# Four chained layers on eight cores: new written orders, pairs of heads per maximum, attention rows loaded by quarters, and products of zeros

## The chip, the cores and the metric

The kernel runs on all 8 cores of one Trainium2 chip. Each core computes two of the sixteen sequences (called 0 and 1 below) from end to end and shares nothing with the others. The time is that of the slowest core, in device microseconds. In the profile PE is TensorE, DVE VectorE, ACT ScalarE, POOL GpSimd and SP SyncE.

## The reference

The input x is 16 sequences of 512 positions by 128 channels. Four layers follow each other, each with its own layer normalizations and a residual:

```python
# 1 gated slot attention: 4 heads, 64 slots, a recurrence over time
hk = hk * ge[:, :, None, :] + k_t[..., :, None] * s_t[..., None, :]
logits = einsum('bhk,bhkm->bhm', q_t * scale, hk); p = softmax(logits)
hv = hv * ge[..., :, None] + s_t[..., :, None] * v_t[..., None, :]
# 2 mixture of experts: 8 experts, two taken per position, and a shared one, hidden size 176
h = silu((x @ w1 + b1) * (x @ w3 + b3)); y = h @ w2 + b2
# 3 softmax attention: 16 heads of size 8, over all 512 positions
# 4 channel mix: r = sigmoid(xr W_r), k = relu(xk W_k)^2, out = r * (k W_v)
```

## The kernel before

Every layer is a set of small steps, and each step has a name such as `s0.a5`: layer (`g` gated slots, `m` experts, `s` softmax attention, `c` channel mix, `x` common), sequence, step and number. The table `ORDERS` (L27 on) writes out for each engine the steps in the order in which it issues them; on TensorE each step also names its PSUM bank (`@3`). No engine ever overtakes within its list: a step that waits holds all behind it. Between engines semaphores count the steps done. A bank is reused when the step that read it has finished (`Banks.claim`, L145).

The gated slots work on chunks of 64 positions: `wr`, `S` (L1559, L1570: state), `dL`, `pk` (L1586 to L1598: softmax over slots), `o`, `ont`, `y`, then `ao` adds to x. The experts use 13 blocks of 128 hidden rows (the last of 48): `ua` and `ub` are the two up-projections (L666, two products each), `wb` spreads the routing weights (L674, bf16), `dn` is the down-projection (L686); `fi`, `th` run on ACT and `bo`, `hi` on DVE. `m0.xt` (L644) brings sequence 0 to the experts.

Softmax attention cuts q and k into two parts each, so that products of parts give full precision. `s.q`, `s.k` (L955) give the parts. `sp` (L856) stores them to DRAM in two DMAs and `lr` (L869 for q, L871 for k) loads them back as rows: for each head of a pair 16 rows of part and dimension beside each other. `lr0` and `lr1` are the halves of a sequence (four pairs of heads, 128 KB a DMA, 8 DMAs a half). Row buffers are a ring of three halves. `a` (L972) is one product of 128 queries by 512 keys whose row maxima DVE takes (L1066). After 32 of them `mx` turns the maxima (L977), `ms` (L876) stores them to DRAM, and `ml` (L883, two DMAs) loads them into spare rows of the same q buffer. Only then may `b` (L988: two products, transposed scores less the maximum) run. ACT takes the exponential of a pair, 128x1024 (L930), `o` (L1002) multiplies by v, and `ot`, `at`, `y` (L1009, L1015, L1021) give the output. A quarter (two pairs of heads) has 8 `b`, and there are four quarters `mx0` to `mx3` in a sequence. SP issues every DMA of this and waits in its own order, so a `ms` stands behind whatever row loads are written ahead of it. Channel mix (L453 to L471) ends the program, with the output store on L402.

Of the kernel before, what the change touches and what calls it, by code (L numbers as in the profile page):

```python
# [14 lines left out]
P = 128  # L15
D = 128
SEQ = 512
# [11 lines left out]
        x0.load x1.load g0.load s0.load c0.load m0.hot m0.load s0.sp s0.lr0 s0.lr1 s0.ms0 s0.ml0 s0.ms1 s0.ml1 s1.sp  # L29
        s1.lr0 s0.ms2 s0.ml2 s0.ms3 s0.ml3 s1.lr1 s1.ms0 s1.ml0 s1.ms1 s1.ml1 s1.ms2 s1.ml2 s1.ms3 s1.ml3 c0.out  # L30
        c1.out c0.end""",
# [9 lines left out]
        s0.xt m1.th1 s0.q m1.fi5 s0.k m1.fi6 m1.th2 m1.th3 m1.th4 m1.th5 m1.th6 m1.fi7 m1.fi8 m1.fi9 m1.fi10 m1.th7
        m1.th8 m1.fi11 m1.fi12 m1.th9 m1.th10 m1.th11 m1.th12 m1.y s0.b0 s0.b1 s0.b2 s0.b3 s0.b4 s0.b5 s0.b6 s1.xt
        s1.k s1.q s0.b7 s0.b8 s0.b9 s0.b10 s0.b11 s0.b12 s0.b13 s0.b14 s0.b15 s0.o0 s0.o1 s0.b16 s0.b17 s0.b18 s0.b19
        s0.b20 s0.b21 s0.b22 s0.b23 s0.b24 s0.b25 s0.b26 s0.b27 s0.b28 s0.o2 s0.b29 s0.b30 s0.b31 s1.b0 s0.o3 s1.b1
        s1.b2 s1.b3 s1.b4 s1.b5 s1.b6 s1.b7 s1.b8 s1.b9 s1.b10 s1.b11 s1.b12 s1.o0 s1.b13 s0.at s1.b14 s1.b15 s1.b16
# [20 lines left out]
        s1.v@0 s0.a36@7 s0.a37@2 s0.a38@3 s0.a39@6 s0.a40@4 s0.a41@5 s0.a42@1 s0.o0@7 s0.o1 s0.b8@2 s0.b9@4 s0.a43@6
        s0.a44@2 s0.b10@0 s0.b11@4 s0.a45@3 s0.a46@6 s0.a47@2 s0.a48@0 s0.a49@1 s0.o2 s0.b12@4 s0.b13@2 s0.a50@6
        s0.a51@0 s0.a52@1 s0.a53@4 s0.b14@5 s0.a54@2 s0.a55@3 s0.b15@0 s0.a56@5 s0.a57@6 s0.mx2@4 s0.o3 s0.o4@2
        s0.a58@3 s0.a59@0 s0.a60@1 s0.a61@4 s0.a62@7 s0.a63@5 s0.o5 s0.o6 s0.o7 s1.a0@6 s1.a1@3 s0.b16@0 s0.b17@4
        s0.b18@6 s1.a2@2 s1.a3@0 s0.mx3@1 s0.ot0@3 s0.ot1@2 s0.b19@4 s1.a4@0 s0.b20@6 s1.a5@3 s0.b21@4 s0.b22@1  # L70
# [5 lines left out]
        s1.a41@0 s1.a42@1 s1.a43@6 s1.a44@4 s1.a45@5 s1.o0@7 s1.o1 s1.b7@2 s1.a46@0 s1.a47@1 s0.ot3@6 s1.b8@4 s1.a48@2
        s1.a49@3 s1.b9@0 s1.a50@4 s1.b10@5 s1.o2 s1.b11@0 s1.a51@2 s1.a52@3 s1.a53@4 s1.b12@5 s1.o3 s1.mx2@2 s1.a54@0
        s1.a55@1 s1.b13@4 s1.a56@3 s1.b14@6 s0.at@2 s1.ot0@0 s1.a57@4 s1.a58@5 s1.b15@1 s1.o4@3 s1.a59@4 s1.a60@6
        s1.a61@7 s1.b16@0 s1.b17@4 s1.a62@2 s1.a63@6 s1.b18@0 s1.o5 s1.mx3@2 s1.b19@4 s1.b20@6 s1.b21@0 s0.y@2
        s1.b22@4 s1.b23@6 s1.o6 s1.o7 s1.b24@0 s1.b25@4 s1.b26@6 s1.o8@2 s1.o9 s1.b27@0 s1.b28@4 s1.b29@6 s1.o10  # L80
# [12 lines left out]
        m1.no s0.a20 s0.a21 m1.ao s0.a22 s1.ni s0.a23 s0.a24 s0.a25 s1.si s0.a26 s0.a27 s0.a28 s0.a29 s0.a30 s0.a31
        s0.a32 s0.mx1 s0.a33 s0.a34 s0.a35 s1.ql s1.kl s0.a36 s0.a37 s0.a38 s0.a39 s0.a40 s0.a41 s0.a42 s1.v s0.a43
# [144 lines left out]
def build_common(nc, ctx, x_in):  # L239
# [1468 lines left out]
```

## Time and profile before

| | us |
|---|---|
| runs of the kernel | 319.52, 319.63, 339.62; median 319.63 |
| the profiled execution | 319.4 |
| span of its slowest core (core 1) | 317.7 |
| spans of all cores | 313.6 to 317.7 |
| PE busy | 265.6 (84%) |
| DVE busy | 235.9 (74%) |
| ACT busy | 158.7 (50%) |
| POOL busy | 56.3 (18%) |

Busy is the time within the span of core 1 in which the engine executed something. The rows quoted below are all from the profiled execution. The span leaves out 1.7 us that the execution's time has around it. "Granted clock" is TensorE's clock as a share of full speed.

### The profile page before, as it was taken

To read this page: it belongs to the slowest core of one execution; us is meant where nothing else is said; L and a number is where in the kernel's file an instruction comes from. 1 tells how busy PE (TensorE), PEld (TensorE's weight loads), DVE (VectorE), ACT (ScalarE), POOL (GpSimd) and SP (SyncE) were. 2 spreads that over 40 slices of the span, in tenths; PEclk is the share of its full clock that TensorE was granted. 3 is DMA by queue.
4 is the path that set the end of the run, shared out by engine and by line. 5 is a ranking of instruction groups with operands and counts; after the bars stand their busy time and mean duration, and the time that the engine had idled before them with its cause. 6 is when DMAs were issued, how large, how long until landed. Compare 5 with 4: busy or idle time off the path is not lost.

```text
span 317.7 us, 5497 instructions; the slowest of 8 cores (313.6 to 317.7 us)
## 1 busy us (share of the span) xinstructions
PE 265.6 (84%) x2014; PEld 148.0 (47%) x2014; DVE 235.9 (74%) x620; ACT 158.7 (50%) x226; POOL 56.3 (18%) x52
## 2 busy tenths in 40 slices
PE   5568799987599999987999967889999999997270
PEld 1235568866254765633664643332433434434250
DVE  4626878689568577785659989897997998655664
ACT  1279773143067156343533165273775768994140
POOL 2760000121501010159940011000000000110211
PEclk9989987599799799997999985997998999999956
DMA  5306520000000000000554000333041000000011
GB/s 121 86 7 119 124 79 3 2 2 3 0 2 0 2 0 1 0 1 2 171 117 110 1 5 0 121 79 74 4 102 38 6 0 4 6 2 0 1 34 33
DMA packets 14471, 11.63 MB, mean 37 GB/s; under 512 B 5086, under 2 KB 12849, under 8 KB 13932
## 3 DMA queue, kind: packets, MB, share of 16 engines
q1 hardware_dynamic: 14444, 11.28, 14.4%
q8 instruction: 16, 0.26, 0.3%
q14 instruction: 11, 0.09, 0.1%
HBM read 8.43 MB, written 2.75 MB: 35 GB/s over the span
## 4 chain that ended last, share of the span: by engine, by line
PE 64%; DVE 20%; ACT 5%; issue 4%; SPq 3%; POOL 1%; DMA 1%; DVEq 0%; POOLq 0%; ACTq 0%
PE psum L666 15%; DVE sa_maxima L1066 8%; PE psum L686 8%; PE psum L1002 8%; PE psum L988 5%; PE psum L972 5%; PE psum L674 2%; SPq L359 2%; ACT sa_probs L930 2%; DVE sa_xn L219 1%; PE psum L1407 1%; PE psum L1339 1%; PE psum L955 1%; PE psum L1347 1%; PE psum L1417 1%
## 5 line engine op out<-in xcount | busy, mean ns | idle before, releaser
L1066 DVE TENSOR_REDUCE sa_maxima<-psum 128x1 f32<-128x512 f32 x128 | 79.4, 679 | 6.7 <-PE psum L972 6.5
L930 ACT ACTIVATE sa_probs<-psum 128x1024 f32<-128x1024 f32 x64 | 62.1, 1026 | 20.1 <-PE psum L988 19.8
L666 PE MATMUL psum<-me_xn_t,weights_up 128*128 128x512 f32 (+1 forms) x104 | 52.6, 638 | 0.7 <-ACT me_xn_t L610 0.7
L988 PE MATMUL psum<-sa_q_rows,sa_k_rows 64*128 64x512 f32 x128 | 31.0, 487 | 9.6 <-DVE sa_maxima L1066 5.0
L1002 PE MATMUL psum<-sa_probs,sa_v_one 128*32 128x512 f32 x256 | 34.0, 640 | 0.1
L622 ACT ACTIVATE me_first<-psum,weights_up_bias 128x512 f32<-128x512 f32 (+1 forms) x26 | 17.6, 685 | 31.5 <-PE psum L666 26.6
L972 PE MATMUL psum<-sa_k_rows,sa_q_rows 62*128 62x512 f32 x128 | 32.9, 472 | 0.5 <-DVE sa_maxima L1066 0.2
L666 PEld LDWEIGHTS psum<-me_xn_t,weights_up 128*128 128x128 f32 (+1 forms) x104 | 18.6, 197 | 19.9 <-issue 15.8
L686 PEld LDWEIGHTS psum<-weights_down,me_hidden 128*128 128x128 f32 (+1 forms) x208 | 25.7, 197 | 4.6 <-issue 3.6
L753 DVE SCALAR_TENSOR_TENSOR me_both<-psum,weights_up_bias,me_first 128x512 f32<-128x512 f32 (+1 forms) x26 | 20.0, 781 | 9.8 <-PE psum L666 4.6
L988 PEld LDWEIGHTS psum<-sa_q_rows,sa_k_rows 64*128 64x128 f32 x128 | 13.3, 192 | 29.4 <-ACT sa_probs L930 10.3
L686 PE MATMUL psum<-weights_down,me_hidden 128*128 128x128 f32 (+1 forms) x208 | 26.9, 284 | 0.0
L761 DVE TENSOR_TENSOR me_hidden<-me_silu,psum 128x512 f32<-128x512 f32 (+1 forms) x26 | 17.0, 680 | 10.4 <-PE psum L686 7.6
L972 PEld LDWEIGHTS psum<-sa_k_rows,sa_q_rows 62*128 62x128 f32 x128 | 15.9, 199 | 16.6 <-DVE sa_maxima L1066 9.3
L627 ACT ACTIVATE me_silu<-me_both 128x512 f32<-128x512 f32 (+1 forms) x26 | 15.5, 624 | 11.6 <-DVE me_hidden L761 7.2
L227 POOL TENSOR_TENSOR sa_post_rstd<-sa_post_vareps,neg_half 128x4 f32<-128x4 f32 x2 | 2.0, 1006 | 96.4 <-DVE sa_post_vareps L213 96.4
L1223 POOL TENSOR_TENSOR gs_o_rstd<-gs_o_var,neg_half 128x8 f32<-128x8 f32 x4 | 6.5, 1636 | 46.2 <-DVE gs_o_var L1619 46.1
L1002 PEld LDWEIGHTS psum<-sa_probs,sa_v_one 128*32 128x32 f32 x256 | 6.5, 113 | 14.3 <-issue 11.2
L900 POOL MEMSET sa_k_rows<- 32x2048 f32 x6 | 10.9, 1825 | 0.0
L899 POOL MEMSET sa_q_rows<- 32x2048 f32 x6 | 10.8, 1807 | 0.3
L1332 PE MATMUL psum<-gs_w_vf,gs_xn_t 128*128 128x384 f32 x16 | 7.2, 582 | 3.2 <-issue 2.5
L227 POOL TENSOR_TENSOR me_post_rstd<-me_post_vareps,neg_half 128x4 f32<-128x4 f32 x2 | 2.0, 1010 | 43.7 <-DVE me_post_vareps L213 43.7
(248 smaller groups left out, 401.7 us busy)
## 6 DMA issues: line engine op xcount, KB each, us to landing
parts_scratch<-sa_parts SPq DMA_DIRECT2D x4, 512.0 KB, 3.1
sa_q_rows<-parts_scratch SPq DMA_DIRECT2D x16, 128.0 KB
sa_k_rows<-parts_scratch SPq DMA_DIRECT2D x16, 128.0 KB
weights_up<-in_L_ffn_w SPq DMA_DIRECT2D x2, 704.0 KB
weights_down<-in_L_ffn_w SPq DMA_DIRECT2D x1, 704.0 KB
x_res<-in_L_attn_x SPq DMA_DIRECT2D x2, 256.0 KB, 4.3
out<-x_res SPq DMA_DIRECT2D x2, 256.0 KB, 2.3
sa_q_rows<-max_scratch SPq DMA_DIRECT2D x16, 8.0 KB
```

The lines of the kernel that those rows point to most:

```text
L622: act.activation(first[rows, at % FIRSTS, :], c.banks.at("m", "ua", n, g)[rows, :], ACT.Identity, bias=up_bias[0][rows, n:n + 1]).then_inc ...
L627: act.activation(silu[rows, at % SILUS, :], both[rows, at % BOTHS, :], ACT.Silu).then_inc(silu_ready, 1)
L666: pe.matmul(ps[0:size[n], :], up[k][:, n * P:n * P + size[n]], xn_t[:, g % 2, :], start=True, stop=True)\
L686: mm = pe.matmul(ps[:, j * D:(j + 1) * D], hidden[0:size[n], at % HIDDENS, j * P:(j + 1) * P], down[0:size[n], n, :], start=False, stop=(n ...
L753: dve.scalar_tensor_tensor(out=both[rows, at % BOTHS, :], in0=c.banks.at("m", "ub", n, g)[rows, :], scalar=up_bias[1][rows, n:n + 1], in1= ...
L761: dve.tensor_tensor(hidden[rows, at % HIDDENS, :], silu[rows, at % SILUS, :], c.banks.at("m", "wb", n, g)[rows, :], ALU.mult).then_inc(hid ...
L900: ins = pool.memset(k_rows[slot][rest, :, :].bitcast(F32), 1.0)
L930: act.activation(probs[:, unit % UNITS, n % 2 * 2:n % 2 * 2 + 2, n % 4 // 2, :], c.banks.pair_at("s", "b", n, g), ACT.Exp)\
L972: pe.matmul(claim(), q_rows[half % SLOTS][rows, pair % HALF_PAIRS, j * P:(j + 1) * P], k_rows[half % SLOTS][rows, pair % HALF_PAIRS, :], s ...
L988: mm = pe.matmul(ps[:, e, :], k_rows[half % SLOTS][rows, pair % HALF_PAIRS, kb * P:(kb + 1) * P], q_rows[half % SLOTS][rows, pair % HALF_P ...
L1002: mm = pe.matmul(ps[32 * i:32 * i + 32, :], v_one[:, g % 2, kb, h * VW:h * VW + 32], probs[:, unit % UNITS, i, kb % 2, :], start=(kb == 0) ...
L1066: dve.tensor_reduce(maxima[:, g % 2, column:column + 1], c.banks.at("s", "a", n, g), AX.X, ALU.max)\
```

## The change

The kernel gets new lists for all engines, and four edits in code.

- Sequence 0 of the gated slots runs ahead alone; sequence 1's steps from `wr` on stand behind `g0.ao`, among sequence 0's expert steps.
- One `a` step now is both heads of a pair: two products into two adjacent banks and one reduction of 128x2x512. There are 32 `a` steps a sequence, of the same products.
- Rows come in quarters `lr0` to `lr3`, and each DMA covers one pair: 16 DMAs of 32 KB for a quarter, the same bytes in all, with a semaphore for each quarter. SP's list has all four quarters of sequence 0 ahead of `s0.ms0`.
- `x.fill` steps, 34 of them, each two bf16 products of zeros by zeros, stand at places of TensorE's list; their result is never read.
- ACT's new list has 11 table loads where there were 9.

```diff
     "sync": """
-        x0.load x1.load g0.load s0.load c0.load m0.hot m0.load s0.sp s0.lr0 s0.lr1 s0.ms0 s0.ml0 s0.ms1 s0.ml1 s1.sp
-        s1.lr0 s0.ms2 s0.ml2 s0.ms3 s0.ml3 s1.lr1 s1.ms0 s1.ml0 s1.ms1 s1.ml1 s1.ms2 s1.ml2 s1.ms3 s1.ml3 c0.out
+        x0.load x1.load g0.load s0.load c0.load m0.hot m0.load s0.sp s0.lr0 s0.lr1 s0.lr2 s0.lr3 s0.ms0 s0.ml0 s0.ms1
+        s0.ml1 s1.sp s1.lr0 s1.lr1 s0.ms2 s0.ml2 s0.ms3 s0.ml3 s1.lr2 s1.lr3 s1.ms0 s1.ml0 s1.ms1 s1.ml1 s1.ms2 s1.ml2
...
+        if name == "fill":
+            unread = c.banks.claim(pe, "x", name, n, g, c.nothing_set, 1)
+            pe.wait_ge(c.nothing_set, 1)
+            zeros = c.nothing[:, :].unsqueeze(1).broadcast_to([P, TILES, P])
+            for _ in range(2):
+                pe.matmul(unread, c.nothing[:, :], zeros, start=True, stop=True)
+            return
...
             if half >= SLOTS:
-                sp.wait_ge(b_filled, B_N // 2 * (half - SLOTS + 1))
-            pairs = slice(n * HALF_PAIRS * SEQ, (n + 1) * HALF_PAIRS * SEQ)
-            q_src, k_src = (parts_dram[g, i].rearrange("a (e d p) t -> e d a (p t)", e=2, d=DH) for i in range(2))
-            of_part = [DH, PARTS, HALF_PAIRS * SEQ]
-            for e in range(2):
-                for a in range(PARTS):
-                    rows = slice(e * PAIR + a * PARTS * DH, e * PAIR + (a + 1) * PARTS * DH)
-                    sp.dma_start(q_rows[slot][rows, :, :].bitcast(F32).rearrange("r p t -> r (p t)"),
-                                 q_src[e, :, a, pairs].unsqueeze(1).broadcast_to(of_part)).then_inc(rows_loaded[slot], 16)
-                    sp.dma_start(k_rows[slot][rows, :, :].bitcast(F32).rearrange("r p t -> r (p t)"),
-                                 k_src[e, :, :, pairs]).then_inc(rows_loaded[slot], 16)
+                sp.wait_ge(b_filled, B_N // QUADS * (2 * (half - SLOTS) + n % 2 + 1))
+            q_src, k_src = (parts_dram[g, i].rearrange("a (e d p) t -> e p d a t", e=2, d=DH) for i in range(2))
+            for p in range(QUAD_PAIRS):
+                pair, in_slot = n * QUAD_PAIRS + p, n % 2 * QUAD_PAIRS + p
+                for e in range(2):
+                    for a in range(PARTS):
+                        rows = slice(e * PAIR + a * PARTS * DH, e * PAIR + (a + 1) * PARTS * DH)
+                        sp.dma_start(q_rows[slot][rows, in_slot, :].bitcast(F32),
+                                     q_src[e, pair, :, a].unsqueeze(1).broadcast_to([DH, PARTS, SEQ]))\
+                          .then_inc(rows_loaded[2 * slot + n % 2], 16)
+                        sp.dma_start(k_rows[slot][rows, in_slot, :].bitcast(F32), k_src[e, pair])\
+                          .then_inc(rows_loaded[2 * slot + n % 2], 16)
...
+            if pair % QUAD_PAIRS == 0 and j == 0:
+                quad = 2 * (half % SLOTS) + pair % HALF_PAIRS // QUAD_PAIRS
+                pe.wait_ge(rows_loaded[quad], 16 * 4 * PARTS * QUAD_PAIRS * (half // SLOTS + 1))
+            ps = claim(pair=True)
+            for e in range(2):
+                rows = slice(e * PAIR, e * PAIR + ZEROS_END)
+                mm = pe.matmul(ps[:, e, :], q_rows[half % SLOTS][rows, pair % HALF_PAIRS, j * P:(j + 1) * P],
+                               k_rows[half % SLOTS][rows, pair % HALF_PAIRS, :], start=True, stop=True)
+            mm.then_inc(filled[name], 1)
...
-            dve.tensor_reduce(maxima[:, g % 2, column:column + 1], c.banks.at("s", "a", n, g), AX.X, ALU.max)\
+            dve.tensor_reduce(maxima[:, g % 2, n // QUAD_STEPS, :, n % QUAD_STEPS], c.banks.pair_at("s", "a", n, g), AX.X, ALU.max)\
```

The first place is SyncE's queue from the store of sequence 0's parts to the first maxima. Before, L869 and L871 are row loads (16 rows by 2048), L876 is `ms`, L883 is `ml`. Between the first two load rows 14 more are left out, between the last two 6 more. Behind the first `ml` are left out the second `ms` and `ml` and the store of sequence 1's parts, and ahead of the last row its `ms`.

```order
L856 DMA parts_scratch<-sa_parts 128x2x512 x2
L869 DMA sa_q_rows_152<-parts_scratch 16x1x2048
...
L871 DMA sa_k_rows_155<-parts_scratch 16x1x2048
L876 DMA max_scratch<-sa_max_parts 16x2x128
L883 DMA sa_q_rows_152<-max_scratch 2x1024 x2
...
L869 DMA sa_q_rows_156<-parts_scratch 16x1x2048
...
L871 DMA sa_k_rows_157<-parts_scratch 16x1x2048
...
L883 DMA sa_q_rows_154<-max_scratch 2x1024 x2
```

Now, with L876 and L879 as row loads, L884 as `ms` and L891 as `ml`, 62 row loads are left out in the first stretch and 30 in the second.

```order
L861 DMA parts_scratch<-sa_parts 128x2x512 x2
L876 DMA sa_q_rows_152<-parts_scratch 16x1x512
...
L879 DMA sa_k_rows_155<-parts_scratch 16x1x512
L884 DMA max_scratch<-sa_max_parts 16x2x128
L891 DMA sa_q_rows_152<-max_scratch 2x1024 x2
...
L876 DMA sa_q_rows_156<-parts_scratch 16x1x512
...
L879 DMA sa_k_rows_157<-parts_scratch 16x1x512
...
L891 DMA sa_q_rows_154<-max_scratch 2x1024 x2
```

So 64 row loads instead of 16 stand between the parts' store and `s0.ms0`, and 32 instead of 8 ahead of `s0.ms2`; another 32 instead of 8 stand ahead of `s1.ms0`.

The second place is TensorE's list around the first `b` of sequence 0 (L988 before). L972 is `a`, one product a step; L686 is the end of sequence 1's experts.

```order
L977 MATMUL psum<-ident,sa_maxima 16x128
L686 MATMUL psum<-weights_down,me_hidden 128x128 x12
L972 MATMUL psum<-sa_k_rows_153,sa_q_rows_152 128x512 x3
L988 MATMUL psum<-sa_q_rows_152,sa_k_rows_153 128x512 x2
L972 MATMUL psum<-sa_k_rows_153,sa_q_rows_152 128x512 x2
L988 MATMUL psum<-sa_q_rows_152,sa_k_rows_153 128x512 x6
```

Now L1001 is `b`, L983 `a` (two products a step), L689 the experts' `dn`, L285 a fill.

```order
L983 MATMUL psum<-sa_k_rows_153,sa_q_rows_152 128x512 x4
L1001 MATMUL psum<-sa_q_rows_152,sa_k_rows_153 128x512 x2
L689 MATMUL psum<-weights_down,me_hidden 128x128 x8
L983 MATMUL psum<-sa_k_rows_153,sa_q_rows_152 128x512 x2
L983 MATMUL psum<-sa_k_rows_155,sa_q_rows_154 128x512 x2
L689 MATMUL psum<-weights_down,me_hidden 128x128 x4
L1001 MATMUL psum<-sa_q_rows_152,sa_k_rows_153 128x512 x4
L285 MATMUL psum<-nothing 128x512 x2
L983 MATMUL psum<-sa_k_rows_155,sa_q_rows_154 128x512 x2
```

The first `b` now stands ahead of the last three `dn` steps of sequence 1 and of `a15`, where before it stood behind all of the experts' work.

## Rows read from the trace of the kernel before

**Rows 1.** one core's span and clock: core, span, mean granted TensorE clock.

```profile
core 1: 317.7 us, clock 0.910
```

**Rows 2.** by stage: window, length, busy by engine (count), clock, DMA share, GB/s.

```profile
82.00:184.50 102.50, 98.41 (x437) 57.21 (x438) 74.81 (x192) 42.49 (x69) 30.00 (x19) 0.95 0.12 32
...
184.50:288.00 103.50, 93.03 (x557) 37.94 (x555) 85.87 (x197) 70.08 (x78) 4.03 (x4) 0.92 0.13 34
...
288.00:318.00 30.00, 11.61 (x63) 8.42 (x61) 18.33 (x72) 8.14 (x14) 4.03 (x4) 0.78 0.06 18
```

**Rows 3.** timeline of VectorE around 50 to 70 us: start, length, engine, line, operation.

```profile
53.40 3.01 DVE L1559 SCALAR_TENSOR_TENSOR gs_undecayed<-gs_undecayed,gs_decay,psum 128x64 f32<-128x64 f32 x12
56.45 1.81 DVE L1570 TENSOR_TENSOR gs_state<-gs_undecayed,gs_decay 128x448 f32<-128x448 f32 x3
...
66.28 0.69 DVE L1586 TENSOR_TENSOR gs_logit<-psum,gs_keep 128x512 f32<-128x512 f32 x1 [0.46 <-PE psum L1417]
```

**Rows 4.** chain of waits, where the experts' input arrives: start, length, piece.

```profile
82.00 0.67 PE psum L644 x4
```

**Rows 5.** timeline of TensorE, 125 to 201 us.

```profile
125.16 5.71 PE L686 MATMUL psum<-weights_down,me_hidden 128*128 128x128 f32 x48
...
149.05 1.13 PE L955 MATMUL psum<-sa_xn_t,sa_w_k 128*128 128x512 f32 x2
...
184.27 0.38 PE L686 MATMUL psum<-weights_down,me_hidden 48*128 48x128 f32 x2
...
186.83 0.50 PE L988 MATMUL psum<-sa_q_rows,sa_k_rows 64*128 64x512 f32 x2 [1.71 <-DMA sa_q_rows<-max_scratch]
...
199.77 1.02 PE L955 MATMUL psum<-sa_xn_t,sa_w_k 128*128 128x512 f32 x2
```

**Rows 6.** timeline of SyncE's issues: the first sequence's rows and first maxima.

```profile
154.65 0.73 SPq L869 DMA_DIRECT2D sa_q_rows<-parts_scratch  x1
...
165.11 0.64 SPq L871 DMA_DIRECT2D sa_k_rows<-parts_scratch  x1
183.39 0.34 SPq L876 DMA_DIRECT2D max_scratch<-sa_max_parts  x1
...
209.15 0.68 SPq L869 DMA_DIRECT2D sa_q_rows<-parts_scratch  x1
```

**Rows 7.** issue times by tile or line: count, min/median/max ns, first and last start.

```profile
L869 SPq DMA_DIRECT2D sa_q_rows<-parts_scratch x16: 643/643/728, 154.6 to 234.2; - x16
...
L359 SPq DMA_DIRECT2D weights_bias_qk<-in_L_attn_b_qkv x4: 593/598/792, 8.0 to 10.1; - x4
...
L1204 SPq DMA_DIRECT2D gs_norm_w<-in_L_attn_g_norm_w x4: 418/420/427, 4.3 to 5.7; - x4
...
L359 SPq DMA_DIRECT2D weights_down_bias<-in_L_ffn_b x3: 319/328/452, 34.9 to 36.6; - x3
...
L883 SPq DMA_DIRECT2D sa_q_rows<-max_scratch x16: 223/249/334, 184.9 to 274.7; - x16
```

**Rows 8.** busy time by stage, while rows load (columns as in Rows 2).

```profile
160.00:162.00 2.00, 2.00 (x11) 1.29 (x11) 0.00 (x0) 0.54 (x1) 2.00 (x2) 1.00 0.55 123
```

**Rows 9.** VectorE: maxima back to back and the last ones (timeline).

```profile
246.40 4.28 DVE L1066 TENSOR_REDUCE sa_maxima<-psum 128x1 f32<-128x512 f32 x7
...
268.79 3.08 DVE L1066 TENSOR_REDUCE sa_maxima<-psum 128x1 f32<-128x512 f32 x5
```

**Rows 10.** groups by form: count, then busy us, mean ns, idle before.

```profile
L1541 DVE TENSOR_TENSOR gs_gate_log<-gs_gate_log,gs_gate 128x1024 f32<-128x1024 f32 x2 | 2.5, 1225 | 2.5 <-ACT gs_gate L1266 2.5
```

**Rows 11.** ScalarE and TensorE at the end of attention (timelines).

```profile
277.64 5.61 ACT L930 ACTIVATE sa_probs<-psum 128x1024 f32<-128x1024 f32 x6 [0.22 <-PE psum L988]
...
283.59 3.64 PE L1002 MATMUL psum<-sa_probs,sa_v_one 128*32 128x512 f32 x32
```

**Rows 12.** TensorE: a bf16 product of 512 columns, and the tail (timeline).

```profile
109.35 1.03 PE L674 MATMUL psum<-me_wt_bf,me_one_hot 27*128 27x512 bf16 x4
...
305.00 2.05 PE L459 MATMUL psum<-cm_mixed,cm_w_t 128*128 128x512 f32 x2 [2.17 <-issue]
```

More of the change, by code:

```diff
@@ L28 @@
     "sync": """
-        x0.load x1.load g0.load s0.load c0.load m0.hot m0.load s0.sp s0.lr0 s0.lr1 s0.ms0 s0.ml0 s0.ms1 s0.ml1 s1.sp
-        s1.lr0 s0.ms2 s0.ml2 s0.ms3 s0.ml3 s1.lr1 s1.ms0 s1.ml0 s1.ms1 s1.ml1 s1.ms2 s1.ml2 s1.ms3 s1.ml3 c0.out
-        c1.out c0.end""",
+        x0.load x1.load g0.load s0.load c0.load m0.hot m0.load s0.sp s0.lr0 s0.lr1 s0.lr2 s0.lr3 s0.ms0 s0.ml0 s0.ms1
+        s0.ml1 s1.sp s1.lr0 s1.lr1 s0.ms2 s0.ml2 s0.ms3 s0.ml3 s1.lr2 s1.lr3 s1.ms0 s1.ml0 s1.ms1 s1.ml1 s1.ms2 s1.ml2
+        s1.ms3 s1.ml3 c0.out c1.out c0.end""",
     "gpsimd": """
@@ L41 @@
[L41 to L45, printed above, removed]
@@ L66 @@
[L66 to L70, printed above, removed]
@@ L76 @@
[L76 to L80, printed above, removed]
@@ new lines @@
+        s0.b16@2 s0.b17@4 s1.a2@0 s0.mx3@7 s1.a3@2 s0.b18@6 s0.b19@4 s1.a4@0 s1.a5@6 s1.a6@2 s0.b20@4 s0.b21@0
+        s0.b22@4 s0.b23@6 s1.a7@0 s1.a8@2 x0.fill17@4 s1.a9@4 s1.a10@0 s0.o8@6 s0.o9 s1.mx0@7 s0.b24@2 s0.b25@4
+        s1.a11@0 s1.a12@2 s0.o10 s1.a13@4 s1.a14@0 s0.b26@2 s0.o11 s0.b27@4 s1.a15@2 s1.a16@0 s0.o12@7 s1.a17@4
+        s0.b28@2 s0.ot1@6 s0.b29@0 s0.b30@2 s1.a18@4 s0.o13 s1.mx1@6 s0.b31@0 s1.b0@4 s1.a19@2 s0.o14 s1.b1@0 s1.a20@2
+        s1.b2@4 s0.o15 s1.a21@0 s1.a22@2 s1.b3@4 s1.b4@6 s1.b5@0 s1.a23@4 s0.ot2@2 s0.ot3@3 s1.b6@6 s1.b7@4 s1.a24@0
@@ new lines @@
+        s1.o0@2 s1.b8@6 s1.a25@0 s1.b9@4 s1.o1 s1.mx2@3 s1.b10@6 s1.b11@0 s1.a26@4 s1.o2 s1.b12@6 s1.a27@4 s1.a28@0
+        s0.at@3 s1.o3 s1.a29@6 s1.b13@4 s1.a30@0 s1.b14@2 s1.b15@6 s1.a31@4 s1.b16@2 s0.y@0 s1.mx3@1 s1.b17@6 s1.b18@4
+        s1.b19@2 s1.o4@1 s1.o5 s1.b20@6 s1.b21@4 s1.b22@2 s1.o6 s1.o7 s1.b23@6 s1.b24@4 s1.b25@2 s1.o8@0 s1.o9 s1.o10
+        s1.b26@6 s1.b27@4 s1.ot0@2 s1.ot1@3 s1.b28@6 s1.b29@1 s1.o11 s1.b30@4 s1.b31@6 s1.o12@3 s1.o13 s1.o14 s1.o15
+        c0.xt@1 s1.ot2@2 s1.ot3@0 s1.at@0 s1.y@4 c0.r@5 x0.fill18@6 x0.fill19@6 x0.fill20@6 x0.fill21@4 x0.fill22@4
@@ L841, in softmax_attention @@
     parts_stored, max_stored = sem("parts_stored"), sem("max_stored")
-    rows_loaded = [sem(f"rows_loaded{i}") for i in range(SLOTS)]
+    rows_loaded = [sem(f"rows_loaded{i}") for i in range(2 * SLOTS)]
     max_loaded = sem("max_loaded")
@@ L942, in tensor, with claim @@
     def tensor(pe, name, n, g):
[L943 to L944 removed]
+        def claim(pair=False):
+            return c.banks.claim(pe, "s", name, n, g, taken[name], per_seq[name] * g + n + 1, pair=pair)
         if name == "xt":
```

123 lines of the change are left out of this document (61 added, 62 removed).

## The prediction

> **What bounds the kernel now.** I read the core's span first, then busy time by stage, the chain of waits, the timelines of TensorE, VectorE and ScalarE, and last SyncE's queue with the price of its issues. The profiled execution took 319.4 us: the span of 317.7 [rows 1] and 1.7 around it. The median of the runs is 319.63, so the two can be read as one. TensorE is nearly full in the experts' stage and close to it in attention: 98.4 of 102.5 us and 93.0 of 103.5 [rows 2]. In attention VectorE (85.9 of 103.5) and TensorE take turns. The last 30 us hold only 11.6 us of TensorE; they are a chain of short steps of the second sequence. The reader should see in [rows 6] that SyncE issues nothing for long stretches, but issues the 16 row loads of sequence 0 in one run from 154.65 to 165.75, 0.69 us apart, with the first maxima's store at 183.39, and that TensorE's first `b` comes 3.4 us after that store, at 186.83 [rows 5, 6]. In the kernel before, the queue is thus done 17.6 us before it is needed. The change takes that slack and more.
>
> **First sequence ahead.** Sequence 1's decay and state work (3.01 + 1.81 and its copy, 5.2 us), its softmax over slots (ten operations of 128x512 like the one at 66.28, six of them 4.1 us and four 2.4) and `wr` (two, 1.3) stood on VectorE ahead of the experts' input and now stand behind it [rows 3]: 13 us. `m0.xt` moves from 82.0 [rows 4] to about 69. It isn't all won: sequence 1's TensorE work of the gated slots, 11.4 us, now lies between the experts' products, of which some 3 us fill what was idle. Before, the last `dn` of sequence 0 ended 48.9 us after `m0.xt`, at 130.87 [rows 4, 5]; now 69 + 48.9 + 8.4 = 126.3. The first row load came 23.8 us after that end [rows 5, 6], so it comes at 150.1, 4.5 us earlier.
>
> **Row loads: the price that decides.** Their number goes from 32 to 128. An issue took SyncE 0.643 us, its smallest and its median [rows 7], 0.69 with the gap. The trace doesn't show a load of 32 KB in this form. Its bounds: the bytes shrink to a quarter, so it could fall to the 0.22 to 0.25 of the maxima's loads (2 rows of 1024) or the 0.32 of a bias of 8x128 [rows 7]; 128-partition loads cost 0.42. Against that speaks the load of the bias of q and k, only 256 B each and 0.593 at least [rows 7]. It shares with the row loads that the two sides are cut differently (8 by something on one side, a single list of rows on the other). The row loads keep that form, and the minimum is the median, which is what a fixed cost of the form looks like, not a cost of bytes. I take 0.69 each, bounds 0.29 and 0.74 with the gap. Bytes don't bind: 4 MB at 123 GB/s, the rate while rows load [rows 8], is 34 us for all four halves against 88 us of issuing.
>
> The Trainium skill ("DMA: Bandwidth & Descriptors", Rules for kernel authors) says many small transfers should be coalesced, since under 64 KB one pays mostly overhead. Its section Bandwidth gives 0.68 us of transfer at 4 KB and 0.95 at 64 KB, measured from another queue: at an estimated 0.8 us each, one after the other, the sum below would be 128 x 0.11 = 14 us longer, some 362.
>
> **The chain with 0.69.** All 64 loads of sequence 0 stand ahead of `s0.ms0`: 150.1 + 44.2 = 194.3. The maxima are long turned by then: `mx0` needs 8 paired `a` steps of the first quarter. First `b` 3.4 us later, 197.7, against 186.8 before. TensorE waits there, and with it everything behind that `b`: three `dn` steps and two `a`, 3.6 us, end of the experts at 201.3 (before 184.65 [rows 5]). Sequence 1's k came 16.1 us later (200.79 [rows 5]): 217.4. Its first row load was at 209.15 [rows 6], 8.4 later on this core; some of that was VectorE's queue, so 7.5: 224.9. Now 32 loads stand ahead of `s0.ms2`: 247.0. `s0.b16` at 250.4. Then 4.5 us for `b16`, `b17`, `a2`, `mx3`, and `ms3`, `ml3`: 254.9. Another 32 loads ahead of `s1.ms0`: 277.0, and `s1.b0` at 280.4. From there ScalarE sets the pace: 32 exponentials, 0.94 us apart in a row of six [rows 11], or 0.96 with small gaps, 30.7; three copies 3; the last four `o` 3.6 [rows 11]: 317.7. TensorE's work in the stretch, 31 `b`, 13 `a` and the `o`, is about 32 us and lies under it.
>
> **Pairs of heads per maximum.** Two reductions take 2 x 0.61 back to back [rows 9]. An operation of 128x1024 took 1.225 [rows 10] where one of 128x512 took 0.69: a pair costs 0.61 + 0.54 = 1.15. Bounds: nothing to 0.08 gained a pair. I take 0.08, 64 times, 5.1 us of VectorE, which with this chain lies beside the waits and gains nothing. Each step needs two free neighbouring banks; VectorE waits for SyncE anyway.
>
> **Products of zeros.** A bf16 product of 512 columns is 0.25 us [rows 12], 68 of them 17 us of TensorE. They stand where TensorE waits for others, above all in the tail. There the clock was 0.78 [rows 2], and two products of `c1.k` took 2.05 us [rows 12] against 1.13 for two of the same shape at full clock [rows 5]. Bounds: 4 us lost, if the nine fills ahead of `c0.k` hold it, 3 gained by the clock. I take 2 gained. The tail from the last `o` to the end was 317.7 - 287.2 = 30.5 [rows 1, 11], now 28.5. Two more table loads of ScalarE lie in its idle time; if not, 1.3 us each. New orders else: nothing, between 3 gained and 3 lost; their cover is the wait for SyncE.
>
> **Sum.** 317.7 + 28.5 = 346.2, and 1.7 around it: **348 us**, against 319.4. The 128 loads carry it: each 0.01 us of price is 1.3 us. Case's own range: 0.60 to 0.74 a load gives 336 to 354; with the small terms 333 to 357.
>
> **Rivals.**
> - *Cheap issues (the other side).* If the issue time goes with the bytes or the rows' length, as the short loads' 0.22 to 0.32 [rows 7] allow, with the gap at most 0.36, the 64 loads end at 173 and hold nobody. Then the engines bound the end: last maximum before at 271.9 [rows 9], minus 4.5 for the earlier start, minus 5.1 for pairs: 262.3. From there 15.3 to the last `o` as before (287.2 - 271.9), tail 28.5, 1.7: **308 us**. It decides below 0.38 us a load; the change breaks even with before at 0.47. For it speaks that the bytes are a quarter, against it the 256 B load at 0.59.
> - *Middle price.* If the 32 KB loads cost what plain loads do, 0.42 + 0.045 = 0.465 [rows 7]: 348 - 128 x 0.225 = **319 us**. No row of this form is that cheap.
> - *Dearer loads.* If a load of 32 KB holds the chain for longer than its issue, or its issue is as dear as the first of the bias loads, 0.79 [rows 7], the chain grows by 128 x 0.10: **361 us**. Before, 128 KB at 123 GB/s took 1.07 us and the transfers ran behind the issues; 32 KB at that rate is 0.27 [rows 8], which speaks against it.
> - *The reordering doesn't bring the first sequence ahead:* 4.5 us lost, 352 on the main chain; within its range.
>
> **How the numbers follow.** Forecast 0.57, cheap 0.23, middle 0.14, dearer 0.06. A measurement of this kernel tells 2% from no change, 6.4 us. Faster: the cheap case and a little of the middle one, 0.26. Same: 0.11. Slower: 0.63. The range leaves out the dearer loads, and the ends of the cheap case: 307 to 356. Cases of both signs are in it; the likeliest one's own range is 333 to 357.
>
> **What would show it.** In the profile after: SyncE's row loads 0.64 us each, in one run of 64 lasting 44 us from about 150; TensorE waiting 10 us or more for the maxima's load ahead of the first `b`, and again ahead of `s0.b16` and `s1.b0`; VectorE and ScalarE idle behind it; experts' input at 69; paired reductions of 1.2 us; a higher clock in the tail. The prediction is wrong if the loads take under 0.47 us, or if SyncE's runs end before `mx0` is ready.

## The result

The change takes 357.91 and 358.0 us, the kernel before 319.5 to 320.2. Executions in which the cores of one die ran at a lower granted clock than the others, and took longer, are left out of the ratios here and below. The ratio is 1.119, with a 95% interval of 1.116 to 1.123: slower by 12%. The prediction said slower, at 348, with a range up to 356; the time lies just above the range.

The cores of the profiled execution (358.0 us), which is 1.7 over its longest span, as before:

```profile
core 1: 356.3 us, clock 0.886
...
core 4: 352.2 us, clock 0.898
```

Core 1 is read below, as in the kernel before [rows 1]. The page of the profile gives the share of each engine and of each line in the chain that ended last:

```profile
PE 43%; SPq 22%; DVE 10%; issue 9%; POOL 5%; ACT 5%; DMA 4%; DVEq 0%; POOLq 0%; ACTq 0%
SPq L879 11%; SPq L876 11%; PE psum L669 7%; PE psum L1015 6%; PE psum L689 5%; PE psum L1001 3%; PE psum L285 3%; POOL sa_q_rows L907 2%; POOL sa_k_rows L908 2%; PE psum L983 2%; ACT sa_probs L938 2%; DMA max_scratch<-sa_max_parts 1%; PE psum L1331 1%; PE psum L1374 1%; PE psum L1344 1%
```

SyncE's queue had 3% of that chain before, and no row load was among its longest lines. Now the two lines of row loads have 11% each, 78 us. Their prices, by line (count, min/median/max ns, first and last start), answer to the first row of [rows 7]:

```profile
L876 SPq DMA_DIRECT2D sa_q_rows<-parts_scratch x64: 643/643/721, 154.7 to 280.0; - x64
...
L879 SPq DMA_DIRECT2D sa_k_rows<-parts_scratch x64: 643/643/1448, 155.5 to 281.0; - x64
```

A load of 32 KB costs what one of 128 KB did, 0.643 us to issue. SyncE's timeline shows what stands behind the runs of loads (compare [rows 6]):

```profile
154.71 0.72 SPq L876 DMA_DIRECT2D sa_q_rows<-parts_scratch  x1
...
199.41 0.55 SPq L884 DMA_DIRECT2D max_scratch<-sa_max_parts  x1
...
227.63 0.68 SPq L876 DMA_DIRECT2D sa_q_rows<-parts_scratch  x1
...
250.49 0.55 SPq L884 DMA_DIRECT2D max_scratch<-sa_max_parts  x1
...
281.73 0.66 SPq L884 DMA_DIRECT2D max_scratch<-sa_max_parts  x1
```

The first run of 64 loads lasts 44.7 us, and the store of the first maxima is issued at its end, at 199.41, though TensorE had turned them at 188.02. TensorE waits for them, in its timeline (what ended an idle time stands in brackets), and again at `s0.b16` and `s1.b0`:

```profile
188.02 0.28 PE L989 MATMUL psum<-ident,sa_maxima 128*16 128x128 f32 x1
...
203.27 0.80 PE L1001 MATMUL psum<-sa_q_rows,sa_k_rows 64*128 64x512 f32 x2 [8.42 <-DMA sa_q_rows<-max_scratch]
...
254.46 1.22 PE L1001 MATMUL psum<-sa_q_rows,sa_k_rows 64*128 64x512 f32 x4 [8.47 <-DMA sa_q_rows<-max_scratch]
...
285.49 0.80 PE L1001 MATMUL psum<-sa_q_rows,sa_k_rows 64*128 64x512 f32 x2 [4.37 <-DMA sa_q_rows<-max_scratch]
```

Busy time by stage (columns as in [rows 2]): between the experts' end and `s1.b0` TensorE works 55 of 77.5 us, at a granted clock of 0.78.

```profile
208.00:285.50 77.50, 55.14 (x287) 22.37 (x285) 52.36 (x82) 34.16 (x38) 2.02 (x2) 0.78 0.15 43
285.50:325.00 39.50, 38.46 (x264) 14.98 (x264) 24.86 (x56) 33.11 (x37) 2.01 (x2) 0.96 0.01 3
325.00:356.00 31.00, 18.68 (x100) 11.94 (x96) 17.85 (x70) 8.08 (x14) 4.03 (x4) 0.85 0.06 18
```

Two questions were open: whether the loads are the whole cost, and what the rest of the change is worth.

### The profile page after: what moved, and what is told of

It is laid out like the page before. It is cut to its first block, busy times and chain, and to the rows that moved or that the text cites. A ratio compares the mean times of both kernels' runs of the same rounds, so it can differ in the third digit from the quotient of the medians.

```text
span 356.3 us, 5763 instructions; the slowest of 8 cores (352.2 to 356.3 us)
## 1 busy us (share of the span) xinstructions
PE 283.8 (80%) x2082; PEld 152.6 (43%) x2082; DVE 233.7 (66%) x557; ACT 160.9 (45%) x228; POOL 56.3 (16%) x52
## 4 chain that ended last, share of the span: by engine, by line
PE 43%; SPq 22%; DVE 10%; issue 9%; POOL 5%; ACT 5%; DMA 4%; DVEq 0%; POOLq 0%; ACTq 0%
SPq L879 11%; SPq L876 11%; PE psum L669 7%; PE psum L1015 6%; PE psum L689 5%; PE psum L1001 3%; PE psum L285 3%; POOL sa_q_rows L907 2%; POOL sa_k_rows L908 2%; PE psum L983 2%; ACT sa_probs L938 2%; DMA max_scratch<-sa_max_parts 1%; PE psum L1331 1%; PE psum L1374 1%; PE psum L1344 1%
## 5 line engine op out<-in xcount | busy, mean ns | idle before, releaser
L1078 DVE TENSOR_REDUCE sa_maxima<-psum 128x2 f32<-128x1024 f32 x64 | 75.0, 1217 | 36.0 <-PE psum L983 36.0
L669 PE MATMUL psum<-me_xn_t,weights_up 128*128 128x512 f32 (+1 forms) x104 | 51.1, 622 | 0.5 <-ACT me_xn_t L613 0.2
L1001 PE MATMUL psum<-sa_q_rows,sa_k_rows 64*128 64x512 f32 x128 | 30.2, 504 | 23.8 <-DMA sa_q_rows<-max_scratch 21.3
L983 PE MATMUL psum<-sa_k_rows,sa_q_rows 62*128 62x512 f32 x128 | 31.6, 526 | 14.4 <-DMA sa_k_rows<-parts_scratch 10.8
L1015 PE MATMUL psum<-sa_probs,sa_v_one 128*32 128x512 f32 x256 | 35.0, 656 | 0.0
L1001 PEld LDWEIGHTS psum<-sa_q_rows,sa_k_rows 64*128 64x128 f32 x128 | 13.6, 209 | 41.4 <-DMA sa_q_rows<-max_scratch 23.7
L689 PE MATMUL psum<-weights_down,me_hidden 128*128 128x128 f32 (+1 forms) x208 | 29.1, 294 | 0.0
L689 PEld LDWEIGHTS psum<-weights_down,me_hidden 128*128 128x128 f32 (+1 forms) x208 | 26.7, 204 | 4.8 <-issue 4.1
L983 PEld LDWEIGHTS psum<-sa_k_rows,sa_q_rows 62*128 62x128 f32 x128 | 13.7, 217 | 33.5 <-DMA sa_k_rows<-parts_scratch 12.6
L285 PE MATMUL psum<-nothing 128*128 128x512 bf16 x68 | 19.7, 431 | 0.0
L1088 DVE TENSOR_SCALAR sa_max_parts<-psum 16x128 fp32r<-16x128 f32 x8 | 2.2, 275 | 13.7 <-issue 12.4
L285 PEld LDWEIGHTS psum<-nothing 128*128 128x128 bf16 x68 | 6.9, 109 | 9.6 <-issue 4.4
```

Of the source, the lines that this page charges most:

```text
L285: pe.matmul(unread, c.nothing[:, :], zeros, start=True, stop=True)
L669: pe.matmul(ps[0:size[n], :], up[k][:, n * P:n * P + size[n]], xn_t[:, g % 2, :], start=True, stop=True)\
L689: mm = pe.matmul(ps[:, j * D:(j + 1) * D], hidden[0:size[n], at % HIDDENS, j * P:(j + 1) * P], down[0:size[n], n, :], start=False, stop=(n ...
L983: mm = pe.matmul(ps[:, e, :], q_rows[half % SLOTS][rows, pair % HALF_PAIRS, j * P:(j + 1) * P], k_rows[half % SLOTS][rows, pair % HALF_PAI ...
L1001: mm = pe.matmul(ps[:, e, :], k_rows[half % SLOTS][rows, pair % HALF_PAIRS, kb * P:(kb + 1) * P], q_rows[half % SLOTS][rows, pair % HALF_P ...
L1015: mm = pe.matmul(ps[32 * i:32 * i + 32, :], v_one[:, g % 2, kb, h * VW:h * VW + 32], probs[:, unit % UNITS, i, kb % 2, :], start=(kb == 0) ...
```

## The experiments

Kernels measured side by side share one chip and its runs of the kernel before. On the second of three chips even that kernel took 329 to 334 us, with 0.83 to 0.86 of the clock on its slowest cores; each result is therefore read as a ratio to it. On that chip SyncE's issues took the same 0.643 us, so a ratio measured there makes a loss that is waiting for SyncE look somewhat smaller, and ratios of different chips compare only roughly.

### The loads alone, in the kernel before

```diff
-                    sp.dma_start(q_rows[slot][rows, :, :] ..., q_src[e, :, a, pairs] ...)   # 4 pairs, 128 KB
-                    sp.dma_start(k_rows[slot][rows, :, :] ..., k_src[e, :, :, pairs])
+            for p in range(HALF_PAIRS):                                                    # 1 pair, 32 KB
+                        sp.dma_start(q_rows[slot][rows, p, :] ..., q_src[e, pair, :, a] ...)
+                        sp.dma_start(k_rows[slot][rows, p, :] ..., k_src[e, pair])
```

> The kernel before with one thing of the change: each row load covers one pair of heads (32 KB), 128 in all, 64 ahead of s0.ms0, 32 ahead of s0.ms2, 32 ahead of s1.ms0, in the old orders. Theory A: first maxima stored at 154.65 + 44.2 = 198.8 instead of 183.4, s1's first load some 15 later, then 16.5 more for its 24 more issues, then up to 16.5 again, some of which the old order hides: 345 to 355 us. Theory B: near 320 to 325.

Measured: 360.24 us median, 320.34 for the kernel before beside it, ratio 1.129 (1.119 to 1.140). The old orders with the small loads are as slow as the whole change. TensorE's timeline on core 4 shows waits of the same kinds, divided otherwise. It waits longer for rows, since a half's 32 loads must land before the first `a`, where the change needs the 16 of a quarter and waits 7.19 us. It waits less for the first maxima, and 11.59 us for those of sequence 1:

```profile
176.38 1.65 PE L971 MATMUL psum<-sa_k_rows,sa_q_rows 62*128 62x512 f32 x5 [11.52 <-DMA sa_k_rows<-parts_scratch]
...
200.61 0.79 PE L987 MATMUL psum<-sa_q_rows,sa_k_rows 64*128 64x512 f32 x2 [4.00 <-DMA sa_q_rows<-max_scratch]
...
282.48 0.80 PE L987 MATMUL psum<-sa_q_rows,sa_k_rows 64*128 64x512 f32 x2 [11.59 <-DMA sa_q_rows<-max_scratch]
```

It missed its expectation of 345 to 355 by 5 us. The waits for a half's rows, the first and the one for sequence 1 (9.74 us at 246.46), had not been counted; that they are the 5 us is the likeliest reading, not a measured one. Theory B, that the new orders cost the time, falls.

### The change with large loads: 32, and 64

```diff
-        if name == "lr":
+        if name == "lr" and n % 2 == 0:      # 32 loads: 8 of four pairs for a half, at lr0 and lr2
...
-            for p in range(QUAD_PAIRS):      # 64 loads: 8 of two pairs for a quarter
+            pairs = slice(n * QUAD_PAIRS * SEQ, (n + 1) * QUAD_PAIRS * SEQ)
```

> The changed kernel, with the row loads of the kernel before: 8 loads of four pairs of heads (128 KB each) a half, 32 in all instead of 128; all orders, paired maxima and fills stay. Theory A (SyncE's issues of 0.69 us each are the chain): the 16 loads ahead of the first maxima take 11 us and hide again; the end is bound by the engines: last maximum 271.9 - 5.1 = 266.8, 15.3 to the last o, 31.1 tail, 1.7: 315 us, so 43 less than the change. Theory B (the new orders and the fills cost the time, the queue only fills holes): 340 or more.

> The changed kernel, quarters kept, but each load covers both pairs of a quarter (64 KB): 64 loads instead of 128, 32 ahead of the first maxima, 16 ahead of s0.ms2, 16 ahead of s1.ms0. Theory A: a load costs 0.69 whatever its bytes, so the first run lasts 22 us, to 177, before the first maxima are ready; within 1% of the kernel with 32 loads, 315 to 318. If a cost of bytes or of descriptors were at work instead, the issue of 64 KB would differ from 0.643. Theory B: 340 or more.

Measured: 328.64 us with 32 loads, a single run (kernel before 316.4 to 320.3 there), and 322.45 and 323.51 with 64 loads, ratio 1.014 (0.999 to 1.029). So 64 loads fewer bring 35 us: the change's loss is in them. Both missed the 315 to 318 that theory A gave, and the smaller number of loads was the slower one: its cores spanned 321.2 to 326.9, those with 64 loads 314.7 to 321.8. SyncE's timeline with 32 loads (core 0) shows what the estimate left out:

```profile
210.35 1.24 SPq L861 DMA_DIRECT2D parts_scratch<-sa_parts  x2
214.70 0.68 SPq L876 DMA_DIRECT2D sa_q_rows<-parts_scratch  x1
...
220.23 0.44 SPq L883 DMA_DIRECT2D max_scratch<-sa_max_parts  x1
226.46 0.55 SPq L890 DMA_DIRECT2D sa_q_rows<-max_scratch  x2
```

`s0.ms2` is issued the moment the loads of sequence 1 end: the queue still holds it. And `s0.ml2`, which waits for that store to land, comes 6.2 us after it, 6.2 to 6.6 on all eight cores. Behind the 64 KB loads it comes after 2.1 to 2.35 us, behind the 32 KB loads of the change after 1.7 to 1.8, and after 1.45 where no row load stands just ahead. TensorE's `a` waits until 226.28 for the same eight loads, whose issues ended at 220.2. So loads of 128 KB are issued faster than they arrive: 1 MB in the 11.6 us from 214.70 is some 90 GB/s by estimate, where the issues alone took 5.5 us. With 128 KB a load the bytes bind, with 32 KB the issues do.

The same shows at the start. From the first row load to the first `a` it is 12.0 us with 32 loads (core 0), 7.6 with 64 (core 0) and 12.7 with 128 (core 1). The first `a` waits 6.47 us for a whole half with 32 loads, and 2.23 for a quarter with 64. With 64 loads the issue time was 0.643 again, for 64 KB.

### SyncE's order

```diff
-        s0.ml1 s1.sp s1.lr0 s1.lr1 s0.ms2 s0.ml2 s0.ms3 s0.ml3 s1.lr2 s1.lr3 s1.ms0 s1.ml0 s1.ms1 s1.ml1 s1.ms2 s1.ml2
+        s0.ml1 s1.sp s1.lr0 s0.ms2 s0.ml2 s1.lr1 s0.ms3 s0.ml3 s1.lr2 s1.ms0 s1.ml0 s1.lr3 s1.ms1 s1.ml1 s1.ms2 s1.ml2
```

> The kernel with 64 loads, and SyncE's list changed: for sequence 1 only the first quarter's loads (8) stand ahead of s0.ms2, the second quarter's ahead of s0.ms3, the third's ahead of s1.ms0 and the fourth's behind it. In the kernel with 64 loads s0.ms2 was issued the moment its 16 loads ended (223.4) and s1.ms0 likewise (242.8). Theory A (the queue is what holds the maxima): both stores come 5 us earlier and the time falls by 4 to 6 us, to 317 to 319. Theory B (the engines bound it by now): no change within 1%.

Measured: 330.32 us, beside 331.18 for the kernel before on that chip. (This kernel, 64 loads and SyncE's list by quarters, is the mended kernel below.) Cores 2 to 5 of the profiled execution, at 0.94 to 0.95 of the clock, spanned 313.0 to 317.3, against 314.7 to 321.8 with the old list on the chip before. The same kernel took 318.5 us in five rounds on the third chip (below), within the 317 to 319 of theory A, where the old list had 322.45 and 323.51. SyncE's timeline on core 2:

```profile
215.72 0.44 SPq L884 DMA_DIRECT2D max_scratch<-sa_max_parts  x1
...
236.60 0.33 SPq L884 DMA_DIRECT2D max_scratch<-sa_max_parts  x1
```

The second of these rows, `s1.ms0`, no longer follows a load at once (its time was 242.83 with the old list, on core 4 there). TensorE's waits for the maxima's loads are no longer among the 25 largest waits of that core.

The same kind of list was tried with all 128 loads (`s0.ms0` ahead of `lr3`, `s0.ms2` and `ms3` ahead of `s1.lr1`, `s1.ms0` ahead of `s1.lr3`):

> The change with its 128 loads, and only SyncE's list changed: s0.ms0 stands ahead of the fourth quarter's loads, s0.ms2 and ms3 ahead of the second quarter's of sequence 1, s1.ms0 ahead of the last quarter's. Theory A: first maxima at 154.7 + 33 = 188, where mx0 was ready at 188; first b at 191.7 instead of 203.3, sequence 1's k near 211, s0.ms2 at 227, s1.ms0 at 258 behind 32 loads, s1.b0 at 262 instead of 285.5: 334 us, 24 less than the change with the same number of loads. Theory B (the number of loads costs in itself, by memory traffic or descriptors): 350 or more.

Measured: ratio 1.055 (1.042 to 1.068), which would be 337 us on a chip where the kernel before takes 320, beside the 334 of theory A; theory B's 350 lies outside. The change itself has 1.119. So about half of the loss goes by the order alone, with the same loads and bytes. This was the chip with the low clocks, but the same comes out at like clocks: cores of the change that had 0.83 to 0.84 of the clock in other executions spanned 362.5 to 364.8 us, all cores here 344.5 to 348.4 at 0.85, and cores of the kernel before 325 to 331 at 0.85 to 0.86. On core 2 `s0.ms0` was issued at 188.74 as expected, `s0.ms2` at 231.39 and `s1.ms0` at 263.40, 4.4 and 5.4 us later than expected. TensorE no longer waits there for maxima but for the rows that now stand behind them:

```profile
254.03 0.80 PE L983 MATMUL psum<-sa_k_rows,sa_q_rows 62*128 62x512 f32 x2 [8.48 <-DMA sa_k_rows<-parts_scratch]
```

### What the price hangs on

```diff
-                        sp.dma_start(k_rows[slot][rows, in_slot, :].bitcast(F32), k_src[e, pair])
+                        sp.dma_start(k_rows[slot][rows, in_slot, :].bitcast(F32), parts_dram[g, 1, a, 16 * pair:16 * pair + 16, :])
```

> The change with its 128 loads and its lists; the 64 loads of k rows read 16 rows of k that lie one after the other in DRAM, not the rows of their pair, so attention works on other numbers, with the same work. Same bytes, same 16 destination rows, but both sides are now one list of 16 rows. Theory A1 (the price 0.643 is that of the form, two sides cut differently): a k load is issued in 0.32 to 0.42, like the maxima's store of 16 rows (0.32) and the 128-row loads (0.42); 64 loads save 0.22 to 0.32 each, 14 to 21 us: 337 to 344. Theory A2 (any load of rows costs this): 0.643 stays, 358.

Measured: ratio 1.075 (1.059 to 1.091), where the change has 1.119. The two lines on core 2, and the second one on core 7:

```profile
L876 SPq DMA_DIRECT2D sa_q_rows<-parts_scratch x64: 666/667/720, 151.7 to 265.2; - x64
...
L879 SPq DMA_DIRECT2D sa_k_rows<-parts_scratch x64: 318/439/1537, 152.5 to 266.2; - x64
```

```profile
L879 SPq DMA_DIRECT2D sa_k_rows<-parts_scratch x64: 318/551/759, 153.7 to 277.9; - x64
```

With the same bytes and the same 16 destination rows, a load whose two sides are cut alike is issued in 0.318 at best and 0.439 in the median, instead of 0.643, and the time falls with it. So the price isn't one of bytes or of the 16 rows on the chip's side. The edit changes two things at once, though: the sides are cut alike, and the 16 rows lie one after the other in DRAM. Which of the two makes the load cheap, no run separates; for the cut speaks the load of the bias of q and k, 256 B and 0.593 at least [rows 7].

The median was 0.439 on all four even cores and 0.551 on all four odd ones. The even cores spanned 343.0 to 343.2 and the odd ones 352.4 to 354.4; 64 issues with 0.112 us more are 7.2 us of that. Why odd cores pay more, and why the q loads beside them rose from 0.643 to 0.666 at least on every core, stays open.

### Pairs of heads per maximum

```diff
-            dve.tensor_reduce(maxima[..., :, n % QUAD_STEPS], c.banks.pair_at("s", "a", n, g), AX.X, ALU.max)
+            for e in range(2):
+                ins = dve.tensor_reduce(maxima[..., e, ...], c.banks.pair_at("s", "a", n, g)[:, e, :], AX.X, ALU.max)
```

> The kernel with 64 loads and the mended queue, with each paired maximum taken by two reductions of 128x512 instead of one of 128x1024. A pair then takes 1.22 us of VectorE instead of 1.145, 64 times: 4.8 us more of VectorE. If VectorE sets the pace of attention there, 3 to 5 us slower; if ScalarE or TensorE do, within 1%. I expect 1 to 3 us slower.

Measured: 332.88 us beside 330.32, medians of ranges that don't meet (332.05 to 333.34 and 329.8 to 331.75): 2.6 us slower, 0.8%, on the chip with the low clocks, where all cores of the split kernel had 0.86 to 0.87 of the clock in the profiled execution, and half of those of the paired one 0.94. It is within the 1 to 3 us expected, but small beside such differences. The groups of VectorE (busy us, mean ns), split first, paired second, show the price:

```profile
L1079 DVE TENSOR_REDUCE sa_maxima<-psum 128x1 f32<-128x512 f32 x128 | 79.0, 679 | 10.6 <-PE psum L983 10.5
```

```profile
L1078 DVE TENSOR_REDUCE sa_maxima<-psum 128x2 f32<-128x1024 f32 x64 | 74.8, 1216 | 10.3 <-PE psum L983 10.3
```

The pair saves 4.2 us of VectorE. How much of it reaches the time, the 2.6 us can only suggest.

### The products of zeros, and the mended kernel against the one before

```diff
-        c0.r@5 x0.fill18@6 ... x0.fill26@4 c0.k@4
+        c0.r@5 c0.k@4                                # the tail's nine; in the other kernel all 34 steps
```

> The kernel with 64 loads and the mended queue once more, with five rounds, to set it against the kernel before: its cores at a granted clock of 0.94 spanned 313.0 to 317.3 against 313.6 to 317.7 of the kernel before at 0.91 to 0.93. Theory A (with the queue out of the way the rest of the change is worth next to nothing): ratio 0.99 to 1.00.

> As that kernel, without the nine steps of products of zeros (18 products, 4.05 us) ahead of c0.k. There c0.k ended at 294.1 on a core where the channel mix of sequence 1 then had its input scaled 0.8 us later than its own chain asked. Without them c0.k runs 4 us sooner: 0.8 us gained. If instead the clock falls behind the gap, c0.k, c1.k and their neighbours take up to twice their time, 1 to 3 us lost. I expect no change within 0.5%.

> As that kernel, without any of the 34 steps of products of zeros. If the fills' worth is the clock they keep up, this is 1 to 5 us slower, at a lower granted clock in the first 75 us and the last 30; if they are ballast, 1 to 2 us faster.

Measured on one chip, in five rounds: 318.5 us, ratio 0.996 (0.993 to 0.999), for the mended kernel; 318.7, ratio 0.996 (0.993 to 0.9995), without the nine steps ahead of `c0.k`; 322.0, ratio 1.007 (1.004 to 1.010), without any. All fills together are worth 1.1%, 3.5 us; those nine change nothing in the time. The first stage of core 3, with fills and without (the granted clock stands third from the end):

```profile
24.00:77.00 53.00, 46.55 (x727) 31.89 (x725) 37.62 (x102) 25.31 (x49) 5.29 (x4) 0.94 0.22 49
```

```profile
24.00:77.00 53.00, 46.00 (x638) 33.09 (x637) 36.17 (x98) 24.94 (x47) 5.29 (x4) 0.77 0.20 49
```

On core 3 the difference is the largest: over the eight cores this stage had 0.87 to 0.94 with fills and 0.76 to 0.81 without. Yet the gain doesn't arise there. By the medians over the cores of the two profiled executions, `m0.xt` starts at 73.2 in both and `s0.ms0` at 181.4 and 181.5. The last `o` ends at 286.4 with fills and at 287.9 without, and the tail takes 29.4 to 29.6 us with them and 30.0 to 30.8 without. So the higher clock of the first stage did not bring `m0.xt` forward.

An earlier pair, the kernel with 32 loads with and without fills, is not used. Without them it took 341.25 us or more against 328.64, with six of the eight cores of the profiled execution at 0.82 to 0.83 of the clock, so it says nothing on the 313 to 318 expected:

> As the kernel with 32 loads, with the 34 steps of products of zeros taken out of TensorE's list. If the fills ahead of c0.k hold the tail (18 of them took 4.4 us there in the change), the tail is 2 us shorter; if the clock they keep up is worth more, it is up to 3 us longer (the two products of c1.k 2.05 instead of 1.1). I expect within 1% of it, 313 to 318.

The mended kernel (64 loads, SyncE's list by quarters) takes 318.5 us against 319.8 of the kernel before and 358 of the change. It is 11% faster than the change. Against the kernel before it is no more than even: 0.4%, with an interval that just leaves out 1.

## Why the prediction missed by ten

The main mechanism was right: 128 loads of 0.69 us on one queue, three times ahead of maxima that TensorE waits for. The step that failed is the one before it, how far the first sequence comes ahead; two smaller terms, the last stretch and the tail, add to it. The milestones on core 1, in us:

| | predicted | measured |
|---|---|---|
| experts' input `m0.xt` | 69 | 74.2 |
| last `dn` of sequence 0 | 126.3 | 131.0 |
| first row load | 150.1 | 154.7 |
| `s0.ms0`, first `b` | 194.3, 197.7 | 199.4, 203.3 |
| `s1.k` done | 217.4 | 222.6 |
| `s0.ms2`, `s0.b16` | 247.0, 250.4 | 250.5, 254.5 |
| `s1.ms0`, `s1.b0` | 277.0, 280.4 | 281.7, 285.5 |
| last `o` | 317.7 | 325.2 |
| end of the span | 346.2 | 356.3 |

- **Price and number of the loads: right.** Runs of 44.7, 22.9 and 22.4 us against 44.2 and twice 22.1. The cheap, middle and dearer cases are out, by the issue rows above.
- **First sequence ahead: the step that failed.** It was to bring the chain 4.5 us forward, and brought nothing: the first row load stands at 154.71 where it stood at 154.65 [rows 6]. The prediction took the sum of the VectorE work moved away, 13 us, as the distance that `m0.xt` moves. It moved 7.8, from 82.0 to 74.2. The rest of that step held: from `m0.xt` to the last `dn` 56.8 us where 57.3 were forecast (48.9 before; 48.2 of 49.0 us were busy on TensorE there, so sequence 1's work mostly adds), and from there to the first row load 23.7 against 23.8. Of the missing 5.2 us the traces show half. `wr`, 1.3 us, is in the new list still ahead of the experts' input (second line below, at 68.57), and the softmax over slots begins 1.4 us later than before, behind a longer wait for TensorE. The other 2.5 us are not traced. After:

```profile
44.45 0.69 DVE L1598 TENSOR_TENSOR gs_logit<-psum,gs_keep 128x512 f32<-128x512 f32 x1 [4.20 <-PE psum L1429]
...
68.57 1.29 DVE L1560 SCALAR_TENSOR_TENSOR gs_write<-gs_gate,gs_unkeep 128x512 f32<-128x512 f32 x2
```

Before, the same first operation of the softmax, and TensorE from `m0.xt` to the last `dn`:

```profile
43.02 0.69 DVE L1586 TENSOR_TENSOR gs_logit<-psum,gs_keep 128x512 f32<-128x512 f32 x1 [1.92 <-PE psum L1417]
```

```profile
82.00:131.00 49.00, 48.24 (x220) 29.69 (x221) 35.02 (x112) 23.23 (x38) 5.28 (x4) 0.93 0.00 1
```

The last of the rivals, that the reordering brings nothing forward, is thus what happened. It gave 352 us, within the range; only together with the last stretch and the tail does the time leave it. Up to `s1.b0` the chain is 5.1 us late, the last stretch adds 2.4 and the tail 2.6.

- **Sequence 1's first load** came 5.0 us after its k, not 7.5: 2.5 regained. From `s0.ms2` to `s1.ms0` it took 31.2 us, not 30.0.
- **Waits of TensorE for the maxima:** 8.4, 8.5 and 4.4 us, where 10 or more were to show. The stores came as late as the forecast says, but TensorE had also waited for rows ahead of its `a` steps (7.19 us at 167.39, 3.63 at 241.19), which the prediction doesn't have.
- **Last stretch** `s1.b0` to the last `o`: 39.7 against 37.3. ScalarE was idle for 1.69 us behind the first of these exponentials, and for 0.2 to 0.5 us eight times more; TensorE had `o` and `a` steps ahead of them, at half pace right after its wait (1.93 us for eight products of `o`, against 1.07 a little later).
- **Tail:** 29.4 to 29.5 us on six cores and 31.1 on cores 1 and 7, against 28.5. On core 4, one of the six, the clock's gain is there: from `c1.xt` to the end it takes 14.6 us where it took 16.0, with two products of `c1.k` in 1.10 us, where [rows 12] has 2.05. That is 1.4 us, not 2. Ahead of it, from the last `o` to `c1.xt`, it takes 14.9 where it took 14.5. There the nine fills ahead of `c0.k` cost 0.8 us: the mended kernel has 14.9 in this stretch on all eight cores, and 14.1 on all eight without those nine, by way of `c0.y`, which VectorE's new list has ahead of `c1.xn`. Without them the tail is 28.6 to 28.7 us on five cores, and 29.6 to 29.7 on the other three, two of which have `c1.k` at 1.91 us. So the nine fills cost about what they keep, and the time doesn't change. The other 1.6 us on core 1 go with its lower clock there, 0.87 over 325 to 331.
- **Pairs and fills beside the wait for SyncE.** No run takes them alone out of the change. The old kernel with the small loads took 360 us against its 358, so pairs, fills and orders together bring little there. With the queue mended the pairs brought 2.6 us and the fills 3.5.

The rule of the Trainium skill ("DMA: Bandwidth & Descriptors", Rules for kernel authors) that small transfers should be coalesced holds here by measurement: 64 KB loads in place of 32 KB bring the time from 358 to 323. Going on to 128 KB brought nothing more, 328.64. Its transfer times, with which the prediction estimated 362, were not what bound: the change's runs of loads are paced by the issue, 0.69, to the end.

## What to carry to other kernels

Count the issues on a queue and price each by its form, before its bytes; then look what in that queue stands behind them and who waits for it. Loading by quarters gives an earlier start when each load is halved, not cut to a quarter, and when the store that everybody waits for is written between the quarters. Larger loads than that are issued faster than they arrive, and what stands behind them lands late. Work taken off one engine ahead of a stage moves the stage's start by less than its sum, and where it moves into a stage whose engine is full, the stage grows by about what was won: 7.8 us ahead of the experts here, 7.9 within them.

## What the runs showed of the hardware

- The issue of a load took 0.643 us for 128, 64 and 32 KB alike in the form with the two sides cut differently. With both sides alike, and adjacent rows in DRAM, it took 0.318 at least, and 0.439 in the median of the even cores and 0.551 of the odd ones.
- The load that waits for a store of 16 KB was issued 6.2 to 6.6 us after it behind eight loads of 128 KB, 2.1 to 2.35 behind sixteen of 64 KB, 1.7 to 1.8 behind 32 of 32 KB, and 1.45 with none just ahead.
- Shortly after a wait of 7.19 us TensorE's products took about twice their time: eight of the experts' `dn` 2.08 us at 168.97, where later ones took 1.16. The granted clock over 208 to 285.5 was 0.78, a mix of the two levels 1.2 and 2.4 GHz, and over 71 to 131, where TensorE was busy for 59.3 of 60 us, 0.98.
- With products of zeros whose result nobody reads, the clock in the first stage was 0.87 to 0.94 instead of 0.76 to 0.81. All of them together were worth 1.1% of the whole.
